# Gates of three blocks ahead of their down phases, slot indices by matrix products, a last sum in three steps, and moved transposes

## The diff under test

Blocks form groups of three (the last of two). In a group all gates run first, each block writing its own columns of `hbuf` (`HCOL`), and then the down phases, tile by tile; `xg` has two halves, and tokens are gathered two blocks ahead. The slot list in DRAM goes: VectorE builds one-hot rows of each slot's column and row, and 32 accumulating matmuls give the token of each slot. In the attention, the transposes of the normalized rows go between the two query projections, those of the queries between the two value projections, and the router's counts are read from PSUM ahead of the residual. In the last sum each tile has three steps, the scale by the standard deviation is done inside the next tile's first step, and gathers run four tiles ahead through more buffers.

```diff
+GROUPS = [[_b for _b in range(3 * _j, min(3 * _j + 3, NBLK))] for _j in range(NSMALL + 1)]
# SyncE: no zeroing of TL and no reading of it back
-            sy.wait_ge(s_tl, 32 * 16)
-            sy.dma_start(out=idxx[:], in_=TL[:].rearrange("(c p) one -> p (c one)", p=128), ...)
# GpSimd: no scatters; order of the gathers
-                    gp.indirect_dma_start(
-                        out=TL[:], out_offset=bass.IndirectOffsetOnAxis(idxy[:, 16 * k + f:16 * k + f + 1], 0),
-                        in_=tok[:, f:f + 1], in_offset=None).then_inc(s_tl, 16)
-            for b in range(1, NBLK):
-                for s in range(2):
-                    gather_pair(b, s)
-                if b + 1 < NBLK:
-                    gather_x(b + 1)
-                for s in range(2, NPAIR):
-                    gather_pair(b, s)
+            for grp in GROUPS:
+                for b in grp:
+                    if b + 2 < NBLK:
+                        gather_x(b + 2)
+                    if b + 1 < NBLK:
+                        for s in range(4):
+                            gather_pair(b + 1, s)
+                for b in grp:
+                    if b + 1 < NBLK:
+                        gather_pair(b + 1, 4)
+                        gather_pair(b + 1, 5)
...
+                if f + 4 < NT:
+                    gather_y(f + 4)
# TensorE: attention
-                if i >= 2:
-                    x1_transpose(i - 2)
                 for h in range(2):
+                    if h == 1 and i >= 2:
+                        x1_transpose(i - 2)
...
                 for h in range(2):
                     if h == 0:
                         te.wait_ge(s_kr, 2 * i + 2)
                     else:
+                        te.wait_ge(s_qhat, 2 * i + 2)
+                        for p in range(8):
+                            mm = te.transpose(bankb(4)[...], qhat[...], idb)
+                        mm.then_inc(s_qtmm, 1)
                         te.wait_ge(s_qr, 2 * i + 1)
                     proj(pbank(i, 4 + h), xsrc(i), wv[h], s_vmm)
# TensorE: slot indices, ahead of the shared down phase
+            te.wait_ge(s_oh, 1)
+            for c in range(32):
+                mm = te.matmul(bank(7, 0, 2 * NTL), ohl[:, c * 128:(c + 1) * 128],
+                               ohpf[:, c * 2 * NTL:(c + 1) * 2 * NTL], start=(c == 0), stop=(c == 31))
+            mm.then_inc(s_ixmm, 1)
             down_shared(0, 0, False)
# TensorE: routed stage
-            for b in range(NBLK):
-                for it in range(16):
-                    gate_up(b + 1, it, ...)
-                te.wait_ge(s_ya, T_OF[b])
-                te.wait_ge(s_yv, T_OF[b])
-                for s in (4, 5):
-                    pair_ready(te, b + 1, s)
-                    for c in range(nsub(b)):
-                        down_part(s, c, c * 128, (lambda ki: G_OF[b] + ki + 1) if c == 0 else None)
+            for grp in GROUPS:
+                for b in grp:
+                    for it in range(16):
+                        gate_up(b + 1, it, ...)
+                for b in grp:
+                    for c in range(nsub(b)):
+                        if T_OF[b] + c >= 2:
+                            te.wait_ge(s_ya, T_OF[b] + c - 1)
+                            te.wait_ge(s_yv, T_OF[b] + c - 1)
+                        for s in (4, 5):
+                            if c == 0:
+                                pair_ready(te, b + 1, s)
+                            down_part(s, c, HCOL[b] + c * 128,
+                                      (lambda ki: G_OF[b] + ki + 1) if c == 0 and b == grp[-1] else None, T_OF[b])
# VectorE: last sum
+            def fin_scale(f):
+                x, m = xfs(U_FIN + f), mv[:, 32 + 2 * (f % 4):34 + 2 * (f % 4)]
+                ve.wait_ge(s_fr, f + 1)
+                ve.tensor_scalar(x, x, m[:, 0:1], mv[:, 40 + f:41 + f], ALU.subtract, ALU.mult).then_inc(s_fo, 1)
...
                 local(ve.scalar_tensor_tensor(x, yslot(f, 0), c12[:, f:f + 1], x, ALU.mult, ALU.add))
+                if f > 0:
+                    fin_scale(f - 1)
                 yield
...
-                yield
-                ve.wait_ge(s_fr, f + 1)
-                ve.tensor_scalar(x, x, m[:, 0:1], mv[:, 40 + f:41 + f], ALU.subtract, ALU.mult).then_inc(s_fo, 1)
                 yield
```

More of the change, by code:

```diff
@@ L40 @@
 ORDER += [("b", PER * NSMALL + a) for a in range(PER)]
+GROUPS = [[_b for _b in range(3 * _j, min(3 * _j + 3, NBLK))] for _j in range(NSMALL + 1)]
+HCOL = []
 XCOL = []
@@ L56 @@
 G_OF = [G_A + 16 * b for b in range(NBLK)] + [G_A + 16 * NBLK]
+for _g in GROUPS:
+    for _b in _g:
+        HCOL.append(sum(128 * nsub(_x) for _x in _g if _x < _b))
 D_A = 16
@@ L178, in build_program @@
     sg = sb("sg", 1024, BF16, off=f0 + 32768)
+    NTL = NSLOT // 128
+    ohl = sb("ohl", 4096, BF16, off=f0)
+    ohpf = sb("ohpf", 32 * 2 * NTL, BF16, off=f0 + 16384)
+    ohh = sb("ohh", 32 * NTL, BF16, off=f0 + 16384 + 5120)
+    ohg = sb("ohg", 32 * NTL, BF16, off=f0 + 16384 + 7680)
     assert pos[0] <= 229344, pos[0]
@@ L193, in xgs, with ysame @@
         return xgt[:, (b % 2) * 2048:(b % 2) * 2048 + 2048]
+    YBUF = [0, 0, 1, 1, 0, 0, 2, 2, 3, 3, 4, 4, 0, 0, 1, 1]
     def yslot(f, k):
-        if f < 8:
-            return ya[:, (f % 2) * 2048 + k * 1024:(f % 2) * 2048 + (k + 1) * 1024]
-        return yb[(f - 8) // 2][:, (f % 2) * 2048 + k * 1024:(f % 2) * 2048 + (k + 1) * 1024]
+        buf = ya if YBUF[f] == 0 else yb[YBUF[f] - 1]
+        return buf[:, (f % 2) * 2048 + k * 1024:(f % 2) * 2048 + (k + 1) * 1024]
+    def ysame(f):
+        return [x for x in range(f) if YBUF[x] == YBUF[f] and x % 2 == f % 2]
     def per_head(ap, n):
@@ L227, in build_program @@
         s_x1bst = [sem(f"x1bst{q}") for q in range(2)]
-        s_tlz, s_tl, s_idxx = sem("tl_zero"), sem("tl_scatter"), sem("idxx")
+        s_idxw, s_oh, s_ixmm, s_idxx = sem("idxw"), sem("one_hots"), sem("idxx_mm"), sem("idxx")
         s_xg = [sem(f"xg{q}") for q in range(4)]
@@ L246, in build_program @@
             sem(n) for n in ("ln_stats", "ln_rstd", "x1", "x1b", "x1t_mm", "x1t_f", "x1t_b", "lg_mm", "lg"))
-        s_re, s_mask, s_rkmm, s_rkrd, s_tab = (
-            sem(n) for n in ("rt_exp", "rt_mask", "rk_mm", "rk_rd", "tables"))
-        s_gmm, s_sg, s_umm, s_h, s_tmm, s_te_a, s_te_v, s_dmm, s_dv, s_ya, s_yv, s_saa, s_sav, s_fsa, s_fst, s_fr, s_fo = (
+        s_re, s_mask, s_rkmm, s_rkrd = (
+            sem(n) for n in ("rt_exp", "rt_mask", "rk_mm", "rk_rd"))
+        s_gmm, s_sg, s_umm, s_h, s_tmm, s_te_a, s_te_v, s_dmm, s_dv, s_ya, s_yv, s_saa, s_sav, s_fsa, s_fy, s_fst, s_fr, s_fo = (
             sem(n) for n in ("g_mm", "silu", "u_mm", "h", "xgt_mm", "xgt_ev_a", "xgt_ev_v", "d_mm", "d_add",
-                             "y_a", "y_v", "sa_a", "sa_v", "fin_sa", "fin_stats", "fin_rstd", "fin_out"))
+                             "y_a", "y_v", "sa_a", "sa_v", "fin_sa", "fin_y", "fin_stats", "fin_rstd", "fin_out"))
         block = stack.enter_context(nc.Block())
@@ L299, in _ @@
             sy.dma_start(out=cbt[:], in_=CB[:]).then_inc(s_const, 16)
-            sy.wait_ge(s_wga, 1)
-            sy.dma_start(out=TL[:].rearrange("(p c) one -> p (c one)", p=128), in_=tb[:, 0:NSLOT // 128].bitcast(I32)).then_inc(s_tlz, 16)
             sy.wait_ge(s_xb[0], 16)
@@ L314, in _ @@
                     sy.dma_start(out=xfs(i), in_=XR[(i + 3) * 128:(i + 4) * 128, :]).then_inc(s_xr[i % 3], 16)
-            for c in range(3):
-                store_shared(sy, c)
-            sy.wait_ge(s_tl, 32 * 16)
-            sy.dma_start(out=idxx[:], in_=TL[:].rearrange("(c p) one -> p (c one)", p=128),
-                         allow_slow_non_contiguous=True).then_inc(s_idxx, 16)
-            for c in range(3, 8):
+            for c in range(8):
                 store_shared(sy, c)
@@ L378, in gather_x @@
                 for c in range(nsub(b)):
-                    if b > 0:
-                        gp.wait_ge(s_tmm, T_OF[b - 1] + min(c + 1, nsub(b - 1)))
+                    if b > 1:
+                        gp.wait_ge(s_tmm, T_OF[b - 1])
                     col = XCOL[b] + c
                     gp.indirect_dma_start(
-                        out=xg[:, c * 1024:(c + 1) * 1024], out_offset=None, in_=XG[:],
-                        in_offset=bass.IndirectOffsetOnAxis(idxx[:, col:col + 1], 0)).then_inc(s_xg[c], 16)
+                        out=xg[:, (b % 2) * 2048 + c * 1024:(b % 2) * 2048 + (c + 1) * 1024], out_offset=None, in_=XG[:],
+                        in_offset=bass.IndirectOffsetOnAxis(idxx[:, col:col + 1], 0)).then_inc(s_xg[2 * (b % 2) + c], 16)
             far_row = gp.to_reg(WROWS - 1)
@@ L403, in _ @@
             shared_pair(5)
[L404 to L409, removed]
-                    gp.indirect_dma_start(
-                        out=TL[:], out_offset=bass.IndirectOffsetOnAxis(idxy[:, 16 * k + f:16 * k + f + 1], 0),
-                        in_=tok[:, f:f + 1], in_offset=None).then_inc(s_tl, 16)
-                if k == 0:
```

(191 more changed lines are left out.)

17 lines of the change are left out of this document (2 added, 15 removed).

## The computation

```
def layer(x):                                   # x: 1 x 16384 x 1024
    # attention blocks of 2048 tokens; gated linear attention, 16 heads of 64
    q, k = elu(x @ Wq.T * SCALE) + 1, elu(x @ Wk.T) + 1
    v, g = x @ Wv.T, sigmoid(x @ Wg.T + bg)
    S_t = g_t * S_{t-1} + k_t (outer) v_t ;  y_t = q_t @ S_t
    x = layernorm(x + y @ Wo.T)
    # feed-forward: one shared expert, and 2 of 8 routed experts per token
    expert(x, Wg, Wu, Wd) = (silu(x @ Wg.T) * (x @ Wu.T)) @ Wd.T     # 1024 -> 2048 -> 1024
    probs = sigmoid(x @ Wr.T + rb);  scores, idx = top_k(probs, 2)
    out = expert(x, shared) + sum over the two of score * expert(x, routed)
    return layernorm(x + out)
```

## Baseline

| | |
|---|---|
| time, median of 3 runs (lowest to highest) | 1946.98 us (1940.09 to 1949.79) |
| profiled execution: its time, its span (slowest core) | 1936.95 us, 1935.4 us |
| spans of the 8 cores | 1894.8 to 1935.4 us |
| PE busy, mean granted clock of that core | 1685.3 us (87%), 0.951 |
| DVE, ACT, POOL busy | 656.1, 425.5, 272.2 us |
| DMA moved | 239.12 MB, mean 124 GB/s |

### Its profile

How to read it: one execution, slowest core, us unless ns; L and a number is a source line. 1 busy time by engine, 2 the same in 40 slices (tenths; PEclk the granted TensorE clock), 3 DMA queues, 4 the chain that set the end, 5 groups by cost and what they waited for, 6 DMA issues and landing times.

```text
span 1935.4 us, 34785 instructions; the slowest of 8 cores (1894.8 to 1935.4 us)
## 1 busy us (share of the span) xinstructions
PE 1685.3 (87%) x12992; PEld 1059.5 (55%) x12992; DVE 656.1 (34%) x1302; ACT 425.5 (22%) x907; POOL 272.2 (14%) x305
## 2 busy tenths in 40 slices
PE   5998888888889959798897988989989899899956
PEld 2444554444444425586575765767757677554422
DVE  2445666676633201121121211112211122114567
ACT  2233444444422101121111211112111122111100
POOL 2000000000000331121111211112111121011220
PEclk9999999999989969899999999999999999899978
DMA  9935111111183497349488395792966929699783
GB/s 153 183 59 88 55 56 56 55 56 56 45 152 56 66 88 160 86 84 176 97 140 173 82 173 122 121 191 66 175 136 112 189 71 176 139 179 233 249 277 114
DMA packets 67425, 239.12 MB, mean 124 GB/s; under 512 B 23680, under 2 KB 27904, under 8 KB 61120
## 3 DMA queue, kind: packets, MB, share of 16 engines
q0 software_dynamic: 42384, 169.69, 50.5%
q1 hardware_dynamic: 24880, 67.22, 10.1%
HBM read 711.27 MB, written 45.65 MB: 391 GB/s over the span
## 4 chain that ended last, share of the span: by engine, by line
PE 58%; DMA 23%; DVE 8%; issue 6%; ACT 2%; another core or an unknown queue 1%; POOL 1%; DVEq 0%; SPq 0%; ACTq 0%; POOLq 0%
PE PS L703 25%; PE PS L714 16%; DMA ring<-WALL,idxw 16%; PE PS L472 11%; PE PS L591 3%; DMA ya<-YS,idxy 2%; DMA xp<-XPW 2%; DMA xg<-XG,idxx 1%; PE PS L566 1%; DVE xf L1081 1%; DVE qhat L1088 1%; DVE xf L1408 1%; DVE bst L1110 1%; DVE bst L1423 1%
## 5 line engine op out<-in xcount | busy, mean ns | idle before, releaser
L703 PE MATMUL PS<-xgt,ring 128*128 128x256 bf16 (+1 forms) x5888 | 575.0, 260 | 46.6 <-DMA ring<-WALL,idxw 29.4
L703 PEld LDWEIGHTS PS<-xgt,ring 128*128 128x128 bf16 x5888 | 508.2, 99 | 111.0 <-issue 52.8
L714 PE MATMUL PS<-ring,hbuf 128*128 128x512 bf16 x1760 | 406.1, 391 | 82.1 <-DMA ring<-WALL,idxw 35.7
L1216 DVE TENSOR_TENSOR hbuf<-sg,PS 128x256 bf16<-128x256 bf16 (+2 forms) x432 | 183.3, 426 | 623.6 <-PE PS L703 531.4
L714 PEld LDWEIGHTS PS<-ring,hbuf 128*128 128x128 bf16 x1760 | 174.1, 100 | 306.0 <-issue 116.6
L921 ACT ACTIVATE sg<-PS 128x256 bf16<-128x256 f32 (+2 forms) x432 | 166.7, 388 | 659.4 <-PE PS L703 581.1
L391 POOL DMA_INDIRECT ring<-WALL,idxw x138 | 137.1, 993 | 839.7 <-PE PS L703 424.3
L703 PE MATMUL PS<-xb,ring 128*128 128x512 bf16 x1024 | 223.6, 381 | 7.3 <-DVE hbuf L1216 6.2
L703 PEld LDWEIGHTS PS<-xb,ring 128*128 128x128 bf16 x1024 | 100.3, 98 | 129.4 <-issue 10.9
L1401 DVE COPY xf<-PS 128x512 f32<-128x512 f32 x39 | 27.0, 692 | 298.8 <-PE PS L714 298.8
L967 ACT ACTIVATE xf<-PS 128x512 f32<-128x512 f32 x39 | 23.3, 597 | 313.0 <-PE PS L714 313.0
(11 more groups left out here) (192 smaller groups left out, 1104.5 us busy)
## 6 DMA issues: line engine op xcount, KB each, us to landing
ring<-WSH POOLq DMA_DIRECT2D x12, 2048.0 KB, 37.7
YS<-xf SPq DMA_DIRECT2D x39, 512.0 KB
xf<-XR SPq DMA_DIRECT2D x16, 512.0 KB, 4.2
X1F<-xf SPq DMA_DIRECT2D x16, 512.0 KB, 3.1
xf<-X1F SPq DMA_DIRECT2D x16, 512.0 KB, 5.6
OUT<-xf SPq DMA_DIRECT2D x16, 512.0 KB
xp<-XPW POOLq DMA_DIRECT2D x4, 1024.0 KB, 45.6
xb<-XW POOLq DMA_DIRECT2D x4, 1024.0 KB, 90.0
```

The costliest lines, as they stand in the source:

```text
L703: mm = te.matmul(bank(2 * up + c % 2, 0, n), ring[q][:, up * 4096 + k * 512 + ii * 128:up * 4096 + k * 512 + (ii + 1) * 128], rhs(k, half) ...
L714: mm = te.matmul(bank(4 + 2 * (c % 2) + oh), hbuf[:, ki * 1024 + hcol:ki * 1024 + hcol + 128], ring[s][:, w0:w0 + 512], start=(ki == 0), s ...
L1216: ve.tensor_tensor(hout, sg[:, (m % 2) * 512:(m % 2) * 512 + n], bank(2 + m % 2, 0, n), ALU.mult).then_inc(s_h, 1)
```

## Measured

The edit cost 1.6% of the run time.

The changed kernel takes 1977.24 us (median of 4 executions, 1973.77 to 2007.94); the kernel before, run beside it, 1944.96 us (1940.09 to 1949.79). The ratio is 1.016, with a 95% interval of 1.012 to 1.020: the change made the kernel slower. The profiled execution took 1973.9 us, its slowest core (7) spans 1972.3 us. Ratios leave out slow executions, such as the one of 2007.94 us.

The account below looks back on a forecast made before the run. It took the routed stage's cycle to be bound by a chain of waits on down-weight loads, not TensorE's work. Gains of 98 + 10 + 25 + 15 = 148 us, trimmed to 135 for overlap, gave 1812 us, range 1770 to 1860.

Parts of the forecast that it names:

- The routed stage was to give 98 us back: Routed stage: with all gates first, down weights load under three gate phases; 14 of 18 us back over seven groups, 98 us.
- A cycle of 110 us instead of 124: Routed stage, one group's cycle: 124.2 us before, about 18 us of it lost on late down weights, 14 expected back.
- 106 us of work in a cycle: Routed stage: TensorE's own work for two and a half blocks of 256, 104 us, say 106 for the small block's shorter matmuls.
- The strongest way to the other side: Routed stage: stores of Y hold evacuations up, TensorE stands some 20 us per group, near 1965 us; slower by over 0.5%: 0.03.
- The attention was to give 25 us: Attention stage: transposes of normalized rows moved one projection later give 15 us, the query transposes perhaps 10.
- the switch to the routed blocks 10 us: First down phase: without the 32 small scatters perhaps 15 of 23.9 us of stalls, less some 5 for VectorE's table work.
- The last sum was to give 15 us: End of kernel: TensorE waits 21.9 us for VectorE's last sums; deeper gathers and the moved scale give about 15.

## Afterwards

### Why the prediction was wrong

The forecast was 1812 us, faster by 135; the change made the kernel slower, 1977 us against 1945, ratio 1.016 (1.012 to 1.020). The main cause is one thing that the forecast priced at zero: with three down phases side by side, the refills of the down slots between blocks of one group have no work of TensorE to hide behind. They move no bytes, yet each lands only after the 2 MB loads issued before it, those of the next group's gate slots. TensorE waits 171 us for them in the span, 16 to 23 us after each group's first down phase and about 4 us after the second. With these refills alone left out, the same kernel took 1797 us where the kernel before took 1958.5 us on the same chip, a ratio of 0.916.

- *The routed stage was to give 98 us back (14 of 18 us in each of seven cycles).* This is the step that failed: on core 7 the stage became 105 us longer. The reasoning on the real loads was right: the down weights of the next expert had time to land under the gates of three blocks. But the forecast looked only at loads that move weights. The kernel issues the refill of slots 4 and 5 for every block, also where the expert stays, and the next down phase waits for its completion. Before, a whole gate phase lay between; now there was nothing between, and four real loads had just been put ahead in GpSimd's order of issue. While TensorE stood still from 930 to 949 us, the DMA engines were 95% busy; when they had nothing left, the refill was reported done. Issuing one of the four loads later cut the refill's time from issue to landing from 20 to 10 us, issuing two later cut it to 3 us. The Trainium skill, "DMA: Bandwidth & Descriptors", section "Queues, rings and completion order", says, in a paragraph on transfers issued by SyncE and ScalarE, that a semaphore increment lands only after every earlier write from the same DMA engine, across its queues. These refills are issued by GpSimd; their trace agrees with such a rule, with 20.1 us behind four loads and 3.0 us with none under way. Whether it is that rule or the order of one queue's descriptors, these runs do not tell apart.
- *The clock was not in the sum.* Behind the stalls of one group the matmuls ran for 7 to 8 us at a mean granted clock of 0.76, so partly at the lower of the two levels; 32 of them took 9.08 us instead of 6.9, and the 64 after the short stall 15.66 us instead of 13.83. Over the seven groups this is 3 to 6 us each, on top of the waits.
- *A cycle of 110 us instead of 124, once the weights come in time; 98 us for the stage.* This was too much even without the refills between the blocks. The cycle is then about 117 us, and the routed stage takes 902 us (another chip and core) where the kernel before took 959: 57 us, not 98. The forecast took all time beyond 106 us of work in a cycle, 18 us, for waiting on weights. But in the kernel before TensorE was idle for only 90 of the stage's 960 us (core 7), less than was to come back; the rest of the 18 us lay in matmuls that ran slower, at a mean granted clock of 0.95. Without the refills TensorE was still busy 443 us of four cycles of 118, since the clock was not full (0.96 to 0.97), and the small block's gates still waited up to 7.6 us for their own empty refill, issued behind the real loads of the down slots. So the 1797 us of that run lies in the range that was forecast for the change, but it does not bear the forecast's sum out.
- *The strongest way to the other side, store buffers holding TensorE some 20 us in each group, 1965 us,* had about the right size and the wrong cause. (Its 1965 us was not worked out; 1812 and seven times 20 make 1952.) With these refills left out, all 160 down matmuls of a group ran in one piece of 34.53 us with the same three store buffers.
- *The attention was to give 25 us, the switch to the routed blocks 10 us.* Both came, and more: 39.9 and 12.7 us on core 7 (30.6 us for the switch on core 1). TensorE's wait at the transposes of the normalized rows fell from 25.2 to 13.3 us and the one at the query transposes, 10.2 us, is gone in that stage. In all, TensorE was idle 58 us of the attention stage where it had been 87, and the same 3983 matmuls were busy 460 us where they had been 472, at a mean granted clock of 0.97 instead of 0.95. The scatters, and with them the waits for the gathered tokens (26.6 us on core 7), are gone. The unexplained stalls at the first down phase that were counted for the switch (23.9 us on core 1) had stood on cores 0 to 3 alone, 16.5 to 24.1 us; core 7 had none.
- *The last sum was to give 15 us.* It gave none: 214.0 us before, 215.5 us after. TensorE's wait for the last sums (22.4 us before on core 7) is gone, but 29.6 us of waiting for VectorE's products came up in the gates beside it. In the trace VectorE stood 19.6 and 16.2 us before the sum of a tile, waiting for its gathered rows, and the product that TensorE needed next came right behind that sum. That the fewer, larger steps and the gathers ahead cause this was read from the trace, not tried. With the refills between blocks left out the same stage took 200 us, with one load issued later 222 us; why it moves so much is open.

With the two gains, the loss and the last sum, core 7 gives -39.9 - 12.7 + 105.3 + 1.5 = +54.2 us, which is its whole difference. Putting the gates and downs back to one block at a time, with the other parts kept, gave 1889.7 and 1917.7 us against 1958.5: the other parts are not what made the kernel slower. (That run's routed stage was still some 60 us longer than before the change, since its down phases went tile by tile and for reasons that were not found.)

### What to carry to other kernels

A transfer that moves nothing still has a completion, and here it came only behind the loads issued before it (20 us behind four, 3 us behind none): when a reordering takes away the work between an issue and its wait, count what is queued ahead, not only what the transfer itself moves. Moving the loads behind only moves the wait to the next empty refill (TensorE waits 4 us at the down phase and 12.6 us at the gates); taking out the transfers that move nothing is what removed it at the down phase. The gate slots are refilled in the same way between the blocks of a group; leaving these refills out too was not tried. And where a stage is shortened by regrouping, go once through the issuing engine's order under the new timing, and ask of each wait which issue it follows.

### What was not expected of the hardware

- An indirect gather with all indices out of range takes 3.0 us from issue to landing when no load is under way, and 20.1 us behind loads of 2 MB that keep the DMA engines 95% busy; GpSimd's own part is 0.99 us in both cases. It is not empty for the queue: 30 such gathers less took 4320 packets off it, 144 each, and 0.02 MB.
- After a stall of 21 us the granted clock was 0.76 over the next 8 us, and again 0.76 over 7 us after one of only 4.1 us that began 9 us after the first had ended; over the next 8 us it was 1.00.
